# Twelve spilled batches in place of sixteen, relus moved, wide column sums, and a last quad added from PSUM

**Profiler page.** The page is one execution under the profiler, slowest core; times in us unless marked ns, Lnnn a source line. Parts: engine busy times, 40 slices in busy tenths (PEclk is TensorE's granted clock), DMA queues, the critical chain, the costliest instruction groups (busy, mean ns, idle before and its releaser), DMA issues.

```text
span 971.4 us, 12575 instructions
## 1 busy us (share of the span) xinstructions
PE 916.9 (94%) x4618; PEld 777.7 (80%) x4618; DVE 726.9 (75%) x1494; ACT 352.0 (36%) x565; POOL 214.1 (22%) x179
## 2 busy tenths in 40 slices
PE   2988889988899999999999999999999999999996
PEld 1755544877788888888898989888888888888885
DVE  7888685699979787785858676767666676767685
ACT  3999717332121121214242424342424242424120
POOL 2777630301111211111111111111111111111111
PEclk9999998799999999999999999999999999999998
DMA  9999980220335171515152424242424242424122
GB/s 359 367 339 359 370 348 1 80 116 1 125 136 189 71 260 57 204 66 194 66 183 78 173 88 173 87 173 87 173 87 174 88 173 86 176 77 162 43 87 87
DMA packets 36299, 149.75 MB, mean 154 GB/s; under 512 B 2832, under 2 KB 2960, under 8 KB 33168
## 3 DMA queue, kind: packets, MB, share of 16 engines
q1 hardware_dynamic: 36240, 148.97, 41.9%
HBM read 107.02 MB, written 41.94 MB: 153 GB/s over the span
## 4 chain that ended last, share of the span: by engine, by line
PE 82%; DVE 9%; ACT 3%; issue 2%; DMA 2%; SPq 0%; ACTq 0%; DVEq 0%
PE ps L1275 66%; PE ps L1215 8%; DVE bmem L911 3%; ACT main L470 2%; PE ps L1075 2%; DMA main<-in_x 2%; PE ps L1054 2%; PE ps L1142 2%; DVE stats L706 2%; PE ps L1198 1%; DVE bmem L904 1%; DVE bmem L923 0%; ACT bmem L496 0%; PE ps L1106 0%; DVE main L999 0%
## 5 line engine op out<-in xcount | busy, mean ns | idle before, releaser
L1275 PE MATMUL ps<-bmem,main 128*128 128x256 f32 x3136 | 694.5, 381 | 6.8 <-DVE main L845 3.1
L1275 PEld LDWEIGHTS ps<-bmem,main 128*128 128x128 f32 x3136 | 592.7, 191 | 84.5 <-DVE main L845 3.5
L989 DVE TENSOR_TENSOR main<-ps,main 128x512 f32<-128x512 f32 (+1 forms) x128 | 79.3, 623 | 87.5 <-PE ps L1275 87.5
L441 POOL TENSOR_TENSOR main<-main 128x256 f32<-128x256 f32 x32 | 25.1, 784 | 520.3 <-ACT main L606 520.3
L577 ACT ACTIVATE main<-ps 128x512 f32<-128x512 f32 x88 | 52.5, 597 | 213.3 <-PE ps L1215 213.3
L431 POOL TENSOR_TENSOR main<-main 128x256 f32<-128x256 f32 (+1 forms) x96 | 92.8, 993 | 139.4 <-DVE main L982 139.4
L999 DVE TENSOR_TENSOR main<-main 128x256 f32<-128x256 f32 (+1 forms) x256 | 119.4, 540 | 0.0
L1215 PEld LDWEIGHTS ps<-w_sb,main 128*128 128x128 f32 x704 | 92.9, 193 | 9.2 <-issue 3.1
L1215 PE MATMUL ps<-w_sb,main 128*128 128x128 f32 x704 | 94.1, 277 | 3.9 <-ACT main L577 3.9
L837 DVE TENSOR_TENSOR main<-main 128x256 f32<-128x256 f32 x112 | 48.0, 429 | 54.9 <-PE ps L1275 51.6
L1075 PE MATMUL ps<-main,ident 128*128 128x512 f32 x128 | 61.8, 617 | 26.9 <-ACT main L470 26.9
(11 more groups left out here) (94 smaller groups left out, 544.3 us busy)
## 6 DMA issues: line engine op xcount, KB each, us to landing
main<-in_x SPq DMA_DIRECT2D x61, 1024.0 KB, 7.1
out<-main SPq DMA_DIRECT2D x32, 1024.0 KB, 4.9
main<-in_x SPq DMA_DIRECT2D x50, 512.0 KB, 5.7
bmem<-in_L_gnn_gumbel SPq DMA_DIRECT2D x8, 1024.0 KB, 8.1
spill<-bmem SPq DMA_DIRECT2D x8, 1024.0 KB, 14.0
main<-spill SPq DMA_DIRECT2D x8, 1024.0 KB, 6.5
w_sb<-in_adj SPq DMA_DIRECT2D x1, 64.0 KB, 1.8
bias_sb<-in_L_gnn_bias SPq DMA_DIRECT2D x1, 0.5 KB, 2.1
```

Source lines behind the costliest of these rows:

```text
L989: dve.tensor_tensor(at, piece(slot, b), at, ALU.add).then_inc(s, 1)
L1275: last = pe.matmul(piece(slot, b)[:, QUARTER * e:QUARTER * (e + 1)], left_[:, blk(c)], right_[:, c, :], start=slot in FRESH and b < 3 and ...
```

**Timings so far.**

| stretch, us from the start | PE busy, us | DVE busy, us | ACT busy, us | granted TensorE clock | DMA GB/s |
|---|---|---|---|---|---|
| 24 to 48 (first pass) | 23.96 | 20.71 | 23.08 | 1.00 | 368 |
| 48 to 110 (first pass) | 53.46 | 52.75 | 57.89 | 1.00 | 363 |
| 110 to 146 (sums, dot products, adjacency) | 30.74 | 27.36 | 10.05 | 0.96 | 337 |
| 146 to 172 (common neighbours) | 23.82 | 15.03 | 18.45 | 0.86 | 1 |
| 172 to 192 (degrees) | 19.07 | 11.37 | 4.46 | 0.66 | 49 |
| 192 to 248 (scaling, quad 0) | 45.32 | 54.54 | 17.66 | 0.97 | 68 |
| 296 to 350 (a loaded quad) | 54.00 | 44.81 | 11.12 | 1.00 | 163 |
| 404 to 460 (weighted quads) | 56.00 | 39.01 | 16.29 | 1.00 | 108 |

**Computes.**

```python
h = relu(layernorm(x, axis=-1))            # per (batch, row), over the 1024 nodes
x_avg = mean of h over the batches         # 1024 x 128
x_norm = x_avg / norm(x_avg)
sim = (x_norm @ x_norm.T + 1) * 0.5
adj = (sim + gumbel0 > 1 - sim + gumbel1)  # 1024 x 1024, zeros and ones
adj_sym = clip(adj + adj.T, 0, 1);  nmask = clip(adj_sym + eye, 0, 1)
common = nmask @ nmask.T
struct = where(adj_sym * (common > 1) > 0, common / common.max() * common, 0)
W = adj * struct
dinv = where(W.sum(0) > 0, W.sum(0) ** -0.5, 0)
Wn = dinv[:, None] * W * dinv[None, :]
out = x + transpose(einsum('sd,sbt->dbt', Wn, h @ weight) + bias)
```

**Change tried.**

- KEPT falls from 16 to 12: two groups of two batches are no longer weighted, copied and spilled in the first pass, and the fourth loaded quad becomes a weighted one. The products are spaced evenly, none in the last round.
- The loads of weight and bias stand behind the first three pairs of x, and VectorE no longer waits for them.
- The first two relus of the reloaded x (`relu_of`) stand behind the squares on ScalarE, not ahead of the copy of the last late product.
- The inner sums of quad 0, slots 0 and 1, move from the adjacency loop to the mask loop on VectorE; those of slots 3 and 4 move ahead of the degrees, into an SBUF region of their own, so the third residual load comes later.
- The maximum over the partitions goes through a diagonal, a matmul with ones and a VectorE maximum in place of a GpSimd all-reduce.
- The column sums multiply by 128 columns of ones and not by one; three banks are written for the start bits, not four.
- GpSimd starts its part of quad 0 only after all inner sums of the graph are made.
- The last quad's slot 6 is added to the result straight from PSUM, and the last pair is stored in three pieces.

```diff
-    KEPT = 2 * ROUNDS
+    KEPT = 12
-    SPILLED = [0, 2] + list(range(GROUP, PAIRS - GROUP, GROUP))
+    SPILLED = list(range(0, 2 * KEPT, GROUP))
...
-            sp.dma_start(w_sb[:, :], weight).then_inc(s_in, 16)
-            sp.dma_start(bias_sb[:, :], bias_col).then_inc(s_in, 16)
...
+                    if p == SINGLE - 1:
+                        sp.dma_start(w_sb[:, :], weight).then_inc(s_in, 16)
+                        sp.dma_start(bias_sb[:, :], bias_col).then_inc(s_in, 16)
...
-            pool.wait_ge(s_pmax, 1)
-            pool.partition_all_reduce(dmax[:, 1:2], dmax[:, 0:1], 128, RMAX).then_inc(s_gmax, 1)
...
+            pool.wait_ge(s_inner, 7)
             for quad in range(QUADS):
                 finish_here(quad, 0)
                 finish_here(quad, 1)
...
-                    if start and g >= 2:
-                        keep(g - 2, 0)
-                        keep(g - 2, 1)
-                    elif not start and g % 2 == 0:
-                        keep(r * 2 + g // 2, 0)
-                        keep(r * 2 + g // 2, 1)
+                    if g % 2 == 0 and (g or not start) and not (g and end):
+                        keep(r * 2 + g // 2 - 1, 0)
+                        keep(r * 2 + g // 2 - 1, 1)
...
-            relu_of(0)
-            relu_of(1)
             keep_late(3, 0)
...
                 square_right(i)
+            relu_of(0)
+            relu_of(1)
...
                 dve.tensor_tensor(adj[:, i, :], bank(PSUM3[i % 3], 2), above[:, i, :], ALU.is_gt).then_inc(s_adj, 1)
-                inner_sum(0, i // 4, i % 4)
...
                 dve.tensor_tensor(nmask[:, i, blk(i)], nmask[:, i, blk(i)], identb[:, :], ALU.max).then_inc(s_nm, 1)
+                inner_sum(0, i // 4, i % 4)
...
+            dve.wait_ge(s_pmax, 1)
+            dve.tensor_scalar(dmax_diag[:, :], ident[:, :], dmax[:, 0:1], None, ALU.mult).then_inc(s_gmax, 1)
...
+            dve.wait_ge(s_every, 1)
+            dve.reduce_max(dmax[:, 1:2], ps[:, ZBANK, 0:128], AX_X).then_inc(s_maxed, 1)
+            dve.wait_ge(s_maxed, 1)
+            step(dve.reciprocal(dmax[:, 2:3], dmax[:, 1:2]))
             inner_sums(0, 2)
-            dve.wait_ge(s_gmax, 1)
-            step(dve.reciprocal(dmax[:, 2:3], dmax[:, 1:2]))
+            dve.wait_ge(s_left, KC)
+            inner_sums(0, 3)
+            inner_sums(0, 4)
             dve.wait_ge(s_col, 2)
...
-                    last = pe.matmul(ps[:, 2, j:j + 1], source[:, blk(j)], ones[:, 0:1], start=part == j == 0,
-                                     stop=True, skip_group_check=True)
+                    last = pe.matmul(ps[:, 2 + j // KC, blk(j % KC)], source[:, blk(j)], ones[:, :],
+                                     start=part == j % KC == 0, stop=True, skip_group_check=True)
+                if part == 1:
+                    pe.wait_ge(s_gmax, 1)
+                    pe.matmul(ps[:, ZBANK, 0:128], ones[:, :], dmax_diag[:, :], start=True, stop=True).then_inc(s_every, 1)
             last.then_inc(s_col, 1)
-            for b in range(YBANK, WBANK):
+            pe.wait_ge(s_maxed, 1)
+            for b in range(YBANK + 1, WBANK):
...
+            def finish_last():
+
+                quad = QUADS - 1
+                y = result(quad, 1, 0)
+                one, six, five, seven = (piece(6, c // 2)[:, QUARTER * (c % 2):QUARTER * (c % 2 + 1)] for c in range(4))
...
+                dve.wait_ge(s_prod, done(quad, 6, 3))
+                dve.wait_ge(s_end, 7)
+                add(y[:, 1, 0:QUARTER], piece(6, 3))
...
-            finish_kept(QUADS - 1, 0, u_keep, s_g21)
+            finish_last()
```

More of the change, by code:

```diff
@@ L11 @@
 AX_X = mybir.AxisListType.X
-RMAX = bass.bass_isa.ReduceOp.max
 def gnn_kernel(nc, x, weight, bias, gumbel, out):
@@ L84, in gnn_kernel @@
         h1 = view(main, 16 * N, HPAIRS * 2 * N).rearrange("p (s b n) -> p s b n", s=HPAIRS, b=2)
+        dmax_diag = view(main, 26 * N + QUARTER, 128)
+        early = view(main, 12 * N, 2 * N).rearrange("p (s k n) -> p s k n", s=2, k=4)
         hsum = view(main, 24 * N, N)
@@ L149, in stationary, with sums_of @@
                              a_block(quad, 1, 1))[slot])
+        EARLY = (3, 4)
+        def sums_of(quad, slot):
+            n = 7 * quad + slot
+            home = early[:, EARLY.index(n)] if n in EARLY else ring[:, n % RING]
+            return tuple(home[:, k, :] for k in range(4))
         XBANK, YBANK, ZBANK, WBANK = 0, 3, 6, 7
@@ L215, in gnn_kernel @@
         s_gmax = sem("s_gmax")
+        s_every = sem("s_every")
+        s_maxed = sem("s_maxed")
         s_com = sem("s_com")
@@ L252, in gnn_kernel @@
         s_low = sem("s_low")
+        s_end = sem("s_end")
         s_st = [sem(f"s_st{k}") for k in range(XSLOTS)]
@@ L344, in load_res, with columns_of, store_last @@
                              ).then_inc(s_res[i % XSLOTS], 16)
+            def columns_of(tile, b0, b1, j):
+                return tile[b0:b1, :, half(j)].rearrange("b t n -> t b n")
+            def store_last():
+                i, quad = PAIRS - 1, QUADS - 1
+                to = out[2 * ORDER[i]:2 * ORDER[i] + 2, :, :]
+                sp.wait_ge(s_low, 16 * quad + 16)
+                sp.dma_start(columns_of(to, 0, 2, 1), result(quad, 1, 1)).then_inc(s_st[i % XSLOTS], 16)
+                sp.wait_ge(s_end, 6)
+                sp.dma_start(columns_of(to, 0, 1, 0), result(quad, 1, 0)[:, 0:1, :]).then_inc(s_st[i % XSLOTS], 16)
+                sp.wait_ge(s_end, 8)
+                sp.dma_start(columns_of(to, 1, 2, 0), result(quad, 1, 0)[:, 1:2, :]).then_inc(s_st[i % XSLOTS], 16)
             def store(i):
@@ L358, in _ @@
             sp.wait_ge(s_bits, 1)
-            for i in range(XSLOTS):
-                load_res(i)
+            load_res(0)
+            load_res(1)
             for quad in range(QUADS):
+                if quad == 1:
+                    sp.wait_ge(s_prod, done(0, 4, 3))
+                    load_res(2)
                 if quad + 1 in LOADED:
@@ L385, in _ @@
             store(PAIRS - 2)
-            store(PAIRS - 1)
+            store_last()
             for k in range(XSLOTS):
-                sp.wait_ge(s_st[k], 16 * len(range(k, PAIRS, XSLOTS)))
+                sp.wait_ge(s_st[k], 16 * (len(range(k, PAIRS, XSLOTS)) + (2 if k == (PAIRS - 1) % XSLOTS else 0)))
         @block.gpsimd
@@ L461, in std, with relu @@
                                scale=0.25).then_inc(s_std, 1)
-            def relu(k, pair, four):
+            def relu(k, pair, four, both_of=(0, 1)):
                 act.wait_ge(s_row, four + 1)
@@ L467, in relu @@
                 wait(act, s_odd, pair - HPAIRS + 1)
-                for b in range(2):
+                for b in both_of:
                     n = pair * 2 + b
@@ L499, in _ @@
             rounds_to_last(act, PAIRS // XPAIRS, first)
-            relu(XPAIRS - 2, PAIRS - 2, PAIRS // 2 - 1)
+            relu(XPAIRS - 2, PAIRS - 2, PAIRS // 2 - 1, (0,))
             std(FOURS - 1, PAIRS // 2, 2, 4)
+            relu(XPAIRS - 2, PAIRS - 2, PAIRS // 2 - 1, (1,))
             relu(XPAIRS - 1, PAIRS - 1, PAIRS // 2)
@@ L635, in _ @@
             dve.wait_ge(s_const, 5)
-            dve.wait_ge(s_in, 32)
             def rows(g, b0, b1):
@@ L697, in first @@
                     before = g >= 1 or not start
-                    at_once = start and g == 1 or end and g >= 2
+                    at_once = start and g == 1 or end and g == FOURS - 1
                     def long_step(c):
@@ L826, in inner_sum @@
                 q = stationary(quad, slot)
-                s1, s2, s3, s4 = (ring[:, n % RING, e, :] for e in range(4))
+                s1, s2, s3, s4 = sums_of(quad, slot)
                 if k == 0:
-                    if n >= RING:
+                    if n >= RING and n not in EARLY:
                         dve.wait_ge(s_prod, 4 * (n - RING) + 4)
@@ L886, in _ @@
                                       ).then_inc(s_edge, 1)
+            dve.wait_ge(s_every, 1)
+            dve.reduce_max(dmax[:, 1:2], ps[:, ZBANK, 0:128], AX_X).then_inc(s_maxed, 1)
+            dve.wait_ge(s_maxed, 1)
+            step(dve.reciprocal(dmax[:, 2:3], dmax[:, 1:2]))
             inner_sums(0, 2)
-            dve.wait_ge(s_gmax, 1)
-            step(dve.reciprocal(dmax[:, 2:3], dmax[:, 1:2]))
+            dve.wait_ge(s_left, KC)
+            inner_sums(0, 3)
+            inner_sums(0, 4)
             dve.wait_ge(s_col, 2)
-            step(dve.tensor_scalar(node[:, 7, :], ps[:, 2, 0:C], dmax[:, 2:3], None, ALU.mult))
+            degrees = bank(2, 2).rearrange("p (c n) -> p c n", c=C)
+            step(dve.tensor_scalar(node[:, 7, :], degrees[:, :, 0], dmax[:, 2:3], None, ALU.mult))
             dve.tensor_scalar(node[:, 0, :], node[:, 7, :], 1e-6, None, ALU.max).then_inc(s_guard, 1)
@@ L989, in add_kept, with finish_kept @@
                     dve.tensor_tensor(at, piece(slot, b), at, ALU.add).then_inc(s, 1)
-            def finish_kept(quad, j, kept_, made):
```

(56 more changed lines are left out.)

**Effect.** The edit saved 1.6% of the run time.

The changed kernel takes 957.78 us (median of 4 runs, 957.18 to 958.12) against 973.25 us before (median of 4, 972.73 to 975.43): a ratio of 0.9836, 95% interval 0.9819 to 0.9853, 15.5 us faster.

What follows compares the result with a forecast made beforehand. The quads were taken as bound by TensorE without a gap, and the time before about 248 us by one chain through all engines. Savings of 28.9 us less 8.6, about 20 us, gave 953 us, range 946 to 961.

Steps and rivals of the forecast that it cites:

- the first pass: Stretch before the dot products: two groups fewer save 4 us and earlier x loads 0.9 us, 4.9 us together.
- the chain up to the column sums: From dot products to column sums: 5.5 us for the relu wait, 2.5 for the clock, 1 for the adjacency loop.
- the column sums and what follows: 128-column sums save 4 us of 11.47, and faster work behind them 2 us, 6 us together.
- the tail: End of the kernel: adds of 3.55 us shrink to about one and the last store is smaller, saving 4.5 us.
- the additional weighted quad: Long run of TensorE: one more quad makes its products there, costing 8.6 us (94.1 us over 11 quads).
- this wait and the clock behind it: Ahead of the common neighbours: TensorE's 5.9 us idle saves 5.5 us, first steps at 1.46 us, not 2.72, save 2.5.
- the 0.9 us for the x loads that go first: First pass: x loads no longer stand behind two other issues, saving 0.9 us.
- the work behind them faster: Behind the column sums: the work that follows runs faster, saving 2 us.
- Quad 0: VectorE full there: two sets of inner sums leave (3 us), four subtractions get quicker (4.55 against 2.8 alone); saves 4.5 us.
- The forecast's 2.8 us for four subtractions alone: Quad 0 on VectorE: four subtractions take 4.55 us beside GpSimd but 2.8 us alone.
- The smaller last store: End of the kernel: a smaller last store, counted with the shorter adds in 4.5 us saved.
- The strongest way to the other side: First pass unchanged, half clock, VectorE waits; only relu wait and tail saved: near 977 us; slower given 0.04.

**Why the prediction was right, and where its terms were off.**

The forecast was 953 us within 946 to 961; measured were 957.78 us. The direction and the main mechanism held. The gain came to 15.5 us and not 20: the forecast's terms add up to 20.3 us, and the profiled spans differ by 15.0. Short were the first pass (by 1.3 us), the chain up to the column sums (0.8), the column sums and what follows (2.8) and the tail (2.0); the additional weighted quad cost 1.4 us less than forecast, which made up for a part.

**The main cause: a load waited for too early.** ScalarE sat in front of the reloaded x until 145 us with the copy behind it that TensorE needed. TensorE idled 5.9 us, and its granted clock was 0.50 from 147 to 153 us, behind the gap. The kernel before (timeline, then a window: length, busy us of each engine, granted clock, DMA share, GB/s):

```profile
143.67 1.24 ACT L521 ACTIVATE main<-main,shift,rstd 128x1024 f32<-128x1024 f32 x1 [20.39 <-DMA main<-in_x]
...
146.37 1.00 ACT L510 ACTIVATE main<-ps 128x1024 f32<-128x1024 f32 x1
...
147.51 2.72 PE L1142 MATMUL ps<-main 128*128 128x512 bf16 x6 [5.92 <-ACT main L510]
```

```profile
147.00:153.00 6.00, 5.49 (x19) 2.46 (x20) 0.92 (x2) 3.45 (x6) 0.00 (x0) 0.50 0.01 1
```

In the changed kernel the way from the start of the dot products to the start of the column sums is 8.2 us shorter (42.30 us, not 50.49), which is over half of the whole gain; the forecast put 9 us on it, 8 of them on this wait and the clock behind it. That the order of the two relus is enough for this is shown: with them moved behind the squares and nothing else changed, the kernel before went from 974.05 to 965.39 us, by 8.7 us. What the forecast did not see is that the spill cut goes a good part of the same way: with two spills fewer ahead in the queue x needs 3.4 us less to land, and putting the relus back into the changed kernel costs only 2.4 us; that it is the queue, and not another edit, is read from the traces and was not run alone. It did not spoil the sum, which had counted the wait once.

**The first pass gave 3.6 us, not 4.9.** Leaving out two groups paid: with sixteen batches spilled again, in the spacing of before, the dot products start 4.5 us later than with twelve. The failed part is the 0.9 us for the x loads that go first. The kernel with sixteen has them as well, and its dot products start no earlier than in the kernel before (125.03 and 124.17 us). The first relu does start 1.4 us earlier in the changed kernel (12.03 against 13.43 us), but VectorE then waits for x until 15.31 us, and the second set of square roots runs at 19.41 us, against 19.22 before: the loads behind set the pace, and the early start is given back within 8 us. The miss is small beside the scatter: in five traces with the first pass of the changed kernel the dot products start between 119.61 and 120.53 us.

**The column sums and what follows gave 3.2 us, not 6.** The sums themselves were sized rightly: 7.6 us and not 11.5, with 4 us forecast. With one-column sums put back the changed kernel takes 960.72 us, 2.9 us more, at a granted clock of 0.66 and not 0.91 from 160 to 180 us. What failed is the step that called the work behind them faster and put nothing on the inner sums that were moved in there. Three sets of inner sums on VectorE now end at 171.9 us, 1.4 us after the last column sum (170.5 us); TensorE idles 2.34 us and then needs 3.48 us, largely at half clock (granted 0.59 from 174 to 178 us), to replicate the scale factors over the partitions. With two of the three sets put back into quad 0 it idles 1.06 us and takes 2.05, and the stretch from the column sums to the scaling takes 12.15 us and not 14.04, against 17.26 before: 5.1 of the 6 us.

**Quad 0 gave 4.6 us for 4.5,** but its two parts are not free of cost elsewhere. The inner sums taken out of it gain 1.0 us net of 2.9. GpSimd's wait gains 1.3 us by the traces: without it seven subtractions take 6.80 us for 4.67, and with it three inner sums take 0.95, 0.94 and 0.83 us for 0.42. (The forecast's 2.8 us for four subtractions alone is four times a single one; in a row four took 2.51 us before and 2.41 after.) The Trainium skill, SBUF — State Buffer, section "SBUF: two separate sides", has a VectorE instruction with two SBUF inputs and a GpSimd instruction that reads SBUF take a shared port pair in turn, for a whole instruction each. The rows just named fit that, as both read two operands from SBUF there, and GpSimd's three additions take 3.91 us beside the subtractions and 2.64 us later; whose turn it was they do not show.

**The products of one more quad cost 7.15 us, not 8.6.** The forecast took the busy time of such matmuls, but the next matmul starts before it ends: in the steady quads before, eight records are busy for 1.05 us, and the next matmul starts 0.89 us after their first (640.81 and 641.70 us), which is 7.1 us for 64. Against the 4.5 us in the first pass the cut from sixteen to twelve is a net loss, as the forecast's own terms had it (4 us against 8.6): with sixteen put back the kernel took 955.65 us, 2.1 us less, in all four runs less than in any of the changed kernel, though the intervals of the two ratios overlap.

**The tail gave 2.5 us, not 4.5.** The adds behind the last matmul fell from 4.4 to 1.4 us, as forecast. The smaller last store gave nothing: 256 KB take 4.6 us from issue to landing where 1024 KB took 4.1 (medians of the last stretch). The traces point to why. Before, the last 1024 KB went out alone. Now all 2 MB of the last two pairs are issued from 949.45 us on, when GpSimd's last additions end, and the last 256 KB, issued at 951.58 us, have the rest ahead of them. Windows of before, then of the changed kernel (the last two figures are the DMA share and GB/s):

```profile
968.00:970.00 2.00, 0.00 (x0) 0.00 (x0) 0.00 (x0) 0.00 (x0) 0.00 (x0) 0.50 1.03 426
```

```profile
951.00:955.00 4.00, 0.00 (x0) 0.00 (x0) 0.44 (x2) 0.00 (x0) 0.00 (x0) 0.74 1.03 405
```

By these rows the amount that leaves behind GpSimd's additions sets the end, and not the size of the last store. This is read from the two traces; no run tried it alone.

The strongest way to the other side named three things, a first pass that keeps its time, a clock at half under wide sums, and new waits for VectorE. Only the third came, at 1.4 us and the half-clock replication behind it. Its 977 us was not fully worked out: the terms it names (5.5 and 4.5 us saved, 2.2 us more for the wide sums, 8.6 us for the quad) come to 974 us, and the waits had no price. Its 13.7 us for wide sums at half clock is also not twice the 7.2 us at full clock.

**What to carry to other kernels.**

When an engine that works in order waits for a load, look at what stands behind that wait in its list; here moving two instructions gave 8.7 us by itself, where the whole package gave 15.5. Before adding up the gains of several edits, ask whether two of them cure the same wait, since it is paid only once: the relu order was worth 8.7 us alone and 2.4 us beside the other edits, a shorter queue among them. Work moved into another engine's waiting time is free only up to the end of that wait: of the 2.9 us that two sets of inner sums left in quad 0, 1.9 came back ahead of it. And a package that gains can hold a part that loses, as the spill cut did by about 2 us.

**What the runs showed of the hardware that was not expected.**

- Matmuls with one column took longer than matmuls with 128 when many followed each other: 64 narrow fp32 records 12.1 us, 64 wide ones 7.6. At full clock the two cost the same (32 records in 3.74 us at a granted clock of 0.99, and in 3.84 us at 1.00); but under the narrow ones the granted clock fell, to 0.65 from 162 to 170 us, with TensorE busy for 7.95 of the 8 us, and under the wide ones it stayed at 1.00, with TensorE busy for 7.56.
- The length of a gap did not alone decide whether the clock fell. Behind 3.18 us of idle time that followed dense fp32 products and transposes the first step ran at full clock (five records in 1.24 us); behind 2.34 us that followed the column sums with their short waits, 16 records took 3.48 us where 2.05 us were enough behind a gap of 1.06 us. What did decide is not shown.
- The last 256 KB took 4.4 us from issue to landing, no less than the 4.1 us of the last stores of 1024 KB before: 1.75 MB had been issued in the 2 us ahead of them, and the DMA engines ran at full share, 405 GB/s, until 955 us.
